# Making bf16 weights with casting DMAs from DRAM to DRAM instead of casts on VectorE and ScalarE

**Profiler page.** How to read it: one execution, slowest core, us unless ns; L and a number is a source line. 1 busy time by engine, 2 the same in 40 slices (tenths; PEclk the granted TensorE clock), 3 DMA queues, 4 the chain that set the end, 5 groups by cost and what they waited for, 6 DMA issues and landing times.

```text
span 3717.0 us, 37568 instructions; the slowest of 8 cores (3682.7 to 3717.0 us)
## 1 busy us (share of the span) xinstructions
PE 2528.0 (68%) x10048; PEld 979.1 (26%) x10048; DVE 2689.2 (72%) x1473; ACT 2191.2 (59%) x2905; POOL 2397.1 (64%) x760
## 2 busy tenths in 40 slices
PE   5883666766764666667755777677656665559999
PEld 2331222222221222222211222222212221114444
DVE  4111888888886889888866888888889999971111
ACT  5551777777764777777746766766555555541111
POOL 9102777767875777667756777777788888862222
PEclk9996777877886877878877888888778886659999
DMA  6648222333236332333333211111431112014443
GB/s 186 176 135 139 84 83 73 85 88 82 72 76 95 93 86 82 102 100 88 85 89 96 74 46 57 46 55 50 48 81 34 37 43 68 23 57 150 158 158 128
DMA packets 185221, 325.93 MB, mean 88 GB/s; under 512 B 79535, under 2 KB 96303, under 8 KB 181816
## 3 DMA queue, kind: packets, MB, share of 16 engines
q1 hardware_dynamic: 185016, 323.53, 32.0%
HBM read 226.87 MB, written 96.61 MB: 87 GB/s over the span
## 4 chain that ended last, share of the span: by engine, by line
PE 37%; DVE 25%; issue 15%; ACT 10%; DMA 6%; POOL 3%; another core or an unknown queue 2%; SPq 1%; DVEq 1%; ACTq 0%; POOLq 0%
DVE hb L656 22%; PE psf L965 12%; PE psf L1142 6%; PE psf L1009 5%; PE psf L1020 4%; POOL pbf L1198 3%; PE psf L983 3%; PE psf L1128 3%; ACT psf L826 3%; DMA brep<-b_sp 2%; ACT lnf L712 2%; PE psf L1044 1%; DMA cd_sp<-uc 1%; DMA xb<-x_tm 1%
## 5 line engine op out<-in xcount | busy, mean ns | idle before, releaser
L1198 POOL TENSOR_TENSOR pbf<-wu,brep 128x2048 bf16<-128x2048 bf16 x512 | 2084.5, 4074 | 768.7 <-DVE hb L656 683.7
L656 DVE TENSOR_TENSOR_SCAN hb<-psf,hst,pbf 128x1024 bf16<-128x1024 f32 x768 | 1751.0, 2332 | 235.7 <-ACT psf L826 175.9
L826 ACT ACTIVATE psf<-dl,aneg 128x1024 f32<-128x1024 f32 x1024 | 1138.2, 1116 | 682.9 <-DVE hb L656 675.5
L1020 PE MATMUL psf<-hb,idb 128*128 128x512 bf16 x2048 | 734.4, 464 | 1020.6 <-DVE hb L656 811.7
L656 DVE TENSOR_TENSOR_SCAN hb<-psf,pbf 128x1024 bf16<-128x1024 f32 x256 | 570.8, 2273 | 141.0 <-ACT psf L826 118.4
L965 PE MATMUL psf<-xh,win 128*128 128x512 bf16 x2048 | 575.0, 440 | 41.5 <-ACT lnf L712 26.3
L1020 PEld LDWEIGHTS psf<-hb,idb 128*128 128x128 bf16 x2048 | 171.2, 102 | 1473.1 <-issue 1378.0
L1009 PE MATMUL psf<-uc,wdt 128*128 128x512 bf16 x2048 | 512.7, 408 | 4.1 <-ACT bsb L769 4.1
L965 PEld LDWEIGHTS psf<-xh,win 128*128 128x128 bf16 x2048 | 225.7, 111 | 392.9 <-issue 230.6
L1009 PEld LDWEIGHTS psf<-uc,wdt 128*128 128x128 bf16 x2048 | 215.0, 105 | 297.3 <-issue 98.7
L678 DVE TENSOR_TENSOR uc<-psf,uc 128x512 f32<-128x512 f32 x64 | 44.3, 692 | 337.1 <-PE psf L1146 337.1
(11 more groups left out here) (74 smaller groups left out, 1872.3 us busy)
## 6 DMA issues: line engine op xcount, KB each, us to landing
win<-win_sp SPq DMA_DIRECT2D x48, 512.0 KB, 5.3
wdt<-wdt_sp SPq DMA_DIRECT2D x48, 512.0 KB, 5.2
wst<-wz_t SPq DMA_DIRECT2D x40, 512.0 KB, 5.6
sz_sp<-szo SPq DMA_DIRECT2D x128, 128.0 KB, 3.9
brep<-b_sp SPq DMA_DIRECT2D x16, 1024.0 KB, 36.9
szr<-sz_sp SPq DMA_DIRECT2D x64, 256.0 KB, 4.0
yb_sp<-yb SPq DMA_DIRECT2D x64, 256.0 KB, 3.5
brep<-yb_sp SPq DMA_DIRECT2D x32, 512.0 KB, 4.9
```

What stands on the lines that cost most here:

```text
L656: h.tensor_tensor_scan(hb[:, m % 8, :], dab[m % 2], pbf[:, m // 2 % 3, s % 2, :], 0.0 if c == 0 else hst[:, j, s:s + 1], ALU.mult, ALU.add ...
L826: h.activation(dab[m % 2], dl[:, q % 2, :], AF.Exp, scale=aneg[:, q % NJ, s:s + 1]).then_inc(a_da, 1)
L1020: x = h.matmul(yps[:, p * HT:(p + 1) * HT], idb[:], hb[:, m % 8, p * HT:(p + 1) * HT], start=(s == 0), stop=False)
L1198: h.tensor_tensor(pbf[:, m // 2 % 3], wu[:, q % 2, None, :].broadcast_to([128, 2, TS]), brep[:, 2 * k:2 * k + 2, :], ALU.mult).then_inc(g_ ...
```

**Starting point.**

| | before |
|---|---|
| time, median of 3 runs | 3729.61 us |
| the three runs | 3729.61, 3943.77, 3711.85 us |
| span of the profiled execution, slowest core | 3717.0 us |
| spans of the 8 cores | 3682.7 to 3717.0 us |
| busy: TensorE / VectorE / ScalarE / GpSimd | 68% / 72% / 59% / 64% |
| VectorE's scans (line 656), busy | 2321.8 us (1751.0 + 570.8) |
| VectorE idle before a scan, until an exponential of ScalarE (line 826) | 294.3 us (175.9 + 118.4) |
| GpSimd idle before a product, until a scan of VectorE | 683.7 us |
| DMA bytes moved | 325.93 MB, mean 88 GB/s |
| the same, mean of the first four 93 us slices | 186, 176, 135, 139 GB/s |
| float32 piece of `win_t` (1024 KB), issue to landing | 8.4 us |
| float32 piece of `wst` (512 KB), issue to landing | 5.6 us |
| broadcast of `b_sp` into `brep` (1024 KB), issue to landing | 36.9 us |

**Computes.**

```python
xn = _layernorm(x)
# recurrent branch, s: d_inner 2048, state 16
r = layernorm(xn) * gamma + beta
u, z = jnp.split(r @ in_proj_w, 2, axis=-1)          # 1024 -> 2 x 2048
u = silu(causal_conv1d(u, conv_w, 4 taps) + conv_b)
Bm = (u @ x_proj_w)[..., 16:]
delta = softplus(u @ dt_proj_w + dt_proj_b)          # 2048 -> 2048
h = h * exp(delta * A) + (u * delta) * Bm            # a scan over time
y = (h.sum(states) + u * D_param) * silu(z)
s = y @ out_proj_w + xn
# ffn branch, g
g = silu(tanh(((xn @ weight) @ aux_weight1) @ aux_weight2 + bias))
out = x + s * g
```

**Change tried.** The float32 weights are turned into bf16 scratch by DMAs that cast, issued by GpSimd, each with 1024 KB of float32 read from DRAM and 512 KB of bf16 written to DRAM: 16 for in_proj, 16 for dt_proj, 20 for the rest. Four of in_proj's are issued at the very start, twelve between the diagonals that GpSimd builds, and the other 36 in a row right before the negation of `aneg`. The tiles for TensorE are then loaded from scratch for all blocks, the first chunk's too, so each such load waits for its cast. Gone are the float32 staging loads, 18 casts on VectorE, 68 on ScalarE, the stores of the cast pieces, and SyncE's waits for them. The size of the ring for GpSimd's DMAs (`dynamic_dma_scratch_size=1024`) stays.

```diff
@@ sync
+                if i >= 2:
+                    filled(h, 1, "z", i - 2)
+                if i < NJ:
+                    h.wait_ge(d_wc[i], 16)
                 h.dma_start(out=win[:, i % 2].rearrange(
                     "p a k m -> p (a k m)"),
                     in_=win_sp[i % NJ]).then_inc(d_win[i % 2], 16)
...
-            for i in range(3):
-                load_w(i)
+            load_item(0)
+            load_item(1)
+
+            def load_wdt(d):
+
+                if d >= 2:
+                    filled(h, 1, "d", d - 2)
+                if d < NJ:
+                    h.wait_ge(d_dc[d], 16)
+                h.dma_start(out=wdt[:, d % 2].rearrange("p k m -> p (k m)"),
+                            in_=wdt_sp[d % NJ]).then_inc(d_wdt[d % 2], 16)
...
             for i in range(NJ):
-                h.wait_ge(v_cw, i + 1)
-                h.dma_start(out=win_sp[i], in_=win[:, i % 2].rearrange(
-                    "p a k m -> p (a k m)")).then_inc(d_wis[i % 2], 16)
-                if i + 3 < NJ + 2:
-                    load_w(i + 3)
                 if i:
+                    if i + 1 < NJ:
+                        load_item(i + 1)
                     store_sz(i - 1)
...
-                if q + 2 < NJ:
-                    stage(wdt_t[q + 2][:, 0:D])
-                if pieces(q):
-                    stage(wz_t[pieces(q)[0]])
...
+                if q + 2 < NQ:
+                    load_wdt(q + 2)
@@ vector
             for i in range(NJ):
-                cast(i)
...
-            cast(NJ)
-            cast(NJ + 1)
@@ scalar
-                        if q + 2 < NJ:
-                            conv_wdt(q, 0)
-                        if pieces(q):
-                            conv_wz(pieces(q)[0])
...
-                    if s == 9:
-                        if q + 2 < NJ:
-                            conv_wdt(q, 1)
-                        if pieces(q):
-                            conv_wz(pieces(q)[1])
@@ gpsimd
+            def narrow(dst, src, done):
+                h.dma_start(out=dst, in_=src).then_inc(done, 16)
+
+            for i in range(4):
+                narrow(win_sp[i], win_t[i], d_wc[i])
...
             for j in range(NJ):
+                if j + 4 < NJ:
+                    narrow(win_sp[j + 4], win_t[j + 4], d_wc[j + 4])
...
             h.wait_ge(a_c, 1)
+            for j in range(NJ):
+                narrow(wdt_sp[j], wdt_t[j], d_dc[j])
+            for a in range(20):
+                narrow(wz_sp[2 * a:2 * a + 2].rearrange(
+                    "a (p b) d -> (a p) (b d)", b=2),
+                    wz_t[2 * a:2 * a + 2].rearrange(
+                        "a (p b) d -> (a p) (b d)", b=2), d_wzs)
             an = aneg.rearrange("p j s -> p (j s)")
             h.tensor_scalar(an, an, -1.0, None, ALU.mult).then_inc(g_c, 1)
```

More of the change, by code:

```diff
@@ L158, in build_program @@
         lnf = sb("lnf", [128, 2, NK, 128])
-        wst = sb("wst", [128, D], F32)
-        wcb = sb("wcb", [128, D])
+        wst = sb("wst", [128, NJ * S], F32)
         bsb = sb("bsb", [S, 2, HT])
@@ L182, in build_program @@
             "p (n d) -> p n d", n=TT)
-        hbf = hb.rearrange("p s t -> p (s t)").bitcast(F32)
-        pbff = pbf.rearrange("p a b t -> p (a b t)").bitcast(F32)
-        wsg = [hbf[:, 0:2048], hbf[:, 2048:4096], pbff[:, 0:2048]]
         cda = uc[:, 1].rearrange("p j (i c) -> p j i c", i=8)
@@ L220, in build_program @@
         d_xns, d_xhs, d_xh = sems("d_xns"), sem("d_xhs"), sem("d_xh")
-        d_wi, v_cw = sems("d_wi", 3), sem("v_cw")
-        d_wis, d_win = sems("d_wis"), sems("d_win")
-        d_wds, d_wdt = sems("d_wds"), sems("d_wdt")
+        d_wc, d_dc = sems("d_wc", NJ), sems("d_dc", NJ)
+        d_win, d_wdt = sems("d_win"), sems("d_wdt")
         g_cd, d_cds, d_cd = sem("g_cd"), sem("d_cds"), sem("d_cd")
-        d_wst, a_wz, d_wzs = sem("d_wst"), sem("a_wz"), sem("d_wzs")
+        d_wzs = sem("d_wzs")
         d_fbs, d_fb = sem("d_fbs"), sem("d_fb")
@@ L250, in lnf_of @@
             return n % 2 if n < TT else 1
-        def pieces(q):
-            return [p for p in (2 * (q - NJ), 2 * (q - NJ) + 1) if 0 <= p < 40]
         @blk.sync
@@ L260, in _ @@
                            (msk, msk_t), (fbx[0:3, 0:D], fb_t),
-                           (wst[:, 0:NJ * S], xpw_t)):
+                           (wst, xpw_t)):
                 h.dma_start(out=t[:] if src is not fb_t else t,
@@ L265, in _ @@
                         in_=alog_t).then_inc(c_ld, 16)
-            def load_w(i):
-                h.dma_start(out=wsg[i % 3], in_=win_t[i] if i < NJ else
-                            wdt_t[i - NJ]).then_inc(d_wi[i % 3], 16)
             def load_x(n):
@@ L328, in load_item @@
             def load_item(i):
-                filled(h, 1, "z", i - 2)
-                h.wait_ge(d_wis[i % 2], 16 * 8)
+                if i >= 2:
+                    filled(h, 1, "z", i - 2)
+                if i < NJ:
+                    h.wait_ge(d_wc[i], 16)
                 h.dma_start(out=win[:, i % 2].rearrange(
@@ L373, in _ @@
             store_ln(2 * TT - 1)
[L374 to L377, removed]
+            load_wdt(0)
+            load_wdt(1)
             store_b(0)
@@ L389, in _ @@
             load_cd(NJ)
[L391 to L401, removed]
             nxt = NJ + 1
@@ L468, in _ @@
                         h.wait_ge(p_ud, (NCH - 1) * NJ)
-                        h.wait_ge(d_wzs, 16 * 40)
+                        h.wait_ge(d_wzs, 16 * 20)
                         for k in range(NK):
@@ L544, in _ @@
             h.tensor_copy(xp3.rearrange("p j s -> p (j s)"),
-                          wst[:, 0:NJ * S]).then_inc(v_c, 1)
+                          wst[:]).then_inc(v_c, 1)
             def stats(n, src):
@@ L566, in norm @@
                 i.then_inc(v_nm, 1)
[L568 to L577, removed]
             for n in range(TT + 1):
@@ L835, in keep @@
                              AF.Copy).then_inc(a_hs, 1)
[L837 to L845, removed]
             def ffn_w_out(m):
@@ L852, in ffn_w_out @@
                                  main[p], AF.Copy).then_inc(e_b[p], 1)
[L854 to L858, removed]
             for q in range(NQ):
@@ L957, in in_proj @@
                 if p == 0 and kind == "u":
[L958 to L961, removed]
+                    h.wait_ge(d_win[i % 2], 16 * (i // 2 + 1))
+                    if i >= NJ:
                         h.wait_ge(d_xh, 16 * (i // NJ))
@@ L999, in dt_proj @@
                 if p == 0:
[L1000 to L1005, removed]
+                    h.wait_ge(d_wdt[d % 2], 16 * (d // 2 + 1))
                 read_out(h, p, "v", c * NJ + NJ - 1)
```

**Effect.** The edit cost 3.2% of the run time.

| | before | after |
|---|---|---|
| time, median of 4 runs each | 3736.53 us | 3845.46 us |
| ratio after to before | | 1.0316, 95% interval 1.0249 to 1.0383 |
| span of the profiled execution | 3717.0 us (core 3) | 3842.0 us (core 6) |
| first broadcast of `b_sp` issued (end of the first stage), this core | 292.6 us | 502.4 us |
| the same, all 8 cores | 289.8 to 293.7 us | 497.2 to 505.0 us |

The change made the kernel 3.2% slower, 118 us by the ratio (93 to 143). The ratios, and the medians from here on, leave out executions in which the cores of a die ran longer at a lower granted clock; of those in the table that leaves medians of 3729.61 and 3844.51 us.

What follows compares the result with a forecast made beforehand. The prediction took TensorE to set the pace in the first stage and VectorE in the scan part. With 45 us gained and 35 us lost, it forecast 10 us faster, 3720 us, between 3650 and 3840.

Steps and rivals of the forecast that it cites:

- which leaves room for nearly all of it before 310 us if a cast runs like a plain transfer: First stage and broadcasts: DMA engines busy 0.63 and 0.80 could fit nearly all 52 MB read and 26 MB written.
- The term of 25 us: Loss forecast for slower broadcasts and a late negation, which the first exponential needs: 25 us.
- The start: First in_proj tiles make a round trip through DRAM and four casts compete with loads of x: 10 us lost.
- The gain: Scan part: step 0 wait, waits at chunk changes and ScalarE's 68 casts, 15 us each, together 45 us gained.
- The wait at step 0: First dt_proj piece staged behind the store of the diagonals, 48.3 us; removing it was to give 15 us.
- The waits at the chunk changes: Two waits for staged pieces, 56.1 us, where broadcasts are awaited as well; removal was to give 15 us.
- The 68 casts of 1.04 us: 71 us of ScalarE in the scan part; a cast can sit right before an awaited exponential: 15 us gained.
- VectorE's 16 casts in the first stage: 1.2 us each where TensorE sets the pace; their removal was to give nothing.
- The other side: Casting DMAs at half the plain load's rate or slower, GpSimd at a full ring, scans 130 us late: about 3830 us.

**Why the prediction was wrong.**

I forecast 3720 us, a gain of 10 us from 45 us gained and 35 us lost; the median rose by 109 us (3736.53 to 3845.46; 118 us by the ratio), outside the range. (A ratio below is to the kernel before, measured with the same run; the first stage ends when the first broadcast is issued.)

**The main cause.** GpSimd issues 52 casting DMAs in rows in the first stage, where TensorE needs SyncE's transfers for each block, and the two queues share the DMA engines, largely by turns: from 160 to 280 us 769 cast packets passed beside 770 of SyncE's, with 94.2% of the engines' time for the former and 3.6% for the latter. A 128 KB store then landed after 60.8 us instead of 3.2. The first stage grew from 293 to 502 us. With 49 of the 52 casts left out, and no float32 staging either, it ended at 288 to 291 us on six cores and the kernel took 3640.2 us (0.9821 of before); with the 16 of in_proj and two others kept it ended at 358 us and the kernel took 3716.7 us (1.0007). With all 52 kept but spread, most of them one a block or one a step, it ended at 326 to 334 us and took 3695.9 us (0.994). The Trainium skill's page "DMA: Bandwidth & Descriptors" says, under "Queues, rings and completion order", that a DMA engine goes round the queues that have work and switches between them at packet boundaries; the 769 beside 770 packets agree, though between 40 and 60 us the numbers were far apart (see what stays open).

**The step that failed: "which leaves room for nearly all of it before 310 us if a cast runs like a plain transfer; slower broadcasts and a late negation cost 25 us".** The condition held: a cast took 4.65 us of all engines for the 1024 KB it reads, and the 52 together 242 us. I then treated the idle share of the DMA engines (0.63 busy between 100 and 160 us before the change) as room that others could fill at no cost. Three things were missed. The room was too small: with 49 casts left out the engines were busy for 0.37 of the first 290 us, which leaves 183 us, less than 242. One late store of z holds up ScalarE's next write to the same buffer, and with it TensorE: ScalarE stood 111.9 us for such stores between 140 and 320 us. And a share is not a turn: with packets of 32 KB and 4.63 us against ones of 0.05 to 0.2 us, equal turns leave the small ones next to nothing. With padded rows, which break the casts into packets of 2 to 4 KB at unchanged bytes, the first stage ended at 421 us instead of 502 and the time fell to 3760.6 us (1.0121 of before). The term of 25 us measured 144 us (502.4 us, and 358.4 with 34 later casts left out). From the first matmul on, about half of this goes with smaller packets: that stretch took 380 us, 307 with padded rows, and 234 with the 34 left out.

**The start, "10 us", measured 67 us** (the first stage ended at 358.4 us with the in_proj casts, 291.4 without). The first in_proj matmul moved from 57.6 to 122.9 us. I counted four casts in competition with the loads of x, but GpSimd went on to issue one with every diagonal, each 5 to 7 us, while a cast takes 4.65 us of the engines. So the row did not end before about 99 us. Here smaller packets helped little (114 us); the engines were full, with a share of 0.93 to 1.00 in that run: 75 us of casts (16 times 4.65) within the first 100. With one cast at the start and the others spread, all of them done, the matmul came at 60.4 us.

**The gain, "together 45 us", measured 67 us (39 to 94) with 49 casts left out, and 84 us by the steps of the trace after the change** (slowest cores; by the medians of the eight cores 3024 us before and 2946 after, 78 us). The interval alone would allow the 45 us; the traces do not. One part was too small, one too large. The wait at step 0, put at 15 us, was about right with 17 to 21 (122.2 us from broadcast to first store, then 105.7 with three casts and ScalarE's copies, and 101.3 after the change). The waits at the chunk changes, put at 15 us because the broadcasts are awaited there as well, gave 52 to 57 over three intervals: the piece waited behind the broadcasts in the queue, so its wait came after theirs and not beside it. And in step 31 SyncE stood 13.2 us for a piece's cast before it could go on to the broadcasts. The 68 casts of 1.04 us, put at 15 us, gave nothing that shows: with 68 copies of that size put back the kernel took 3643.3 us (0.9829), without them 3640.2 (0.9821), with some 39 us open either way. The traces are finer: the 31 intervals after the first store of y, with 58 copies in them, took 1472 to 1483 us on the eight cores, and without copies, after the change, 1479 to 1485. That VectorE's 16 casts in the first stage give nothing was right: two blocks take 27.2 us with and without them.

**The other side, named with 3830 us, was near in time and wrong in cause.** It had casts at half the rate of a plain load and GpSimd standing at a full ring, with the scans 130 us late. But a cast took 4.65 us of the engines, and the ring was full only for the last three issues, for 3.4 to 4.5 us each, and GpSimd's negation ran at 160 us while the first scan came at 522 us:

```profile
149.55 0.49 POOL L1067 DMA_DIRECT2D wz_sp<-wz_t  x1 [3.38 <-issue]
154.56 0.49 POOL L1067 DMA_DIRECT2D wz_sp<-wz_t  x1 [4.52 <-issue]
159.59 0.49 POOL L1067 DMA_DIRECT2D wz_sp<-wz_t  x1 [4.54 <-issue]
160.10 0.86 POOL L1100 TENSOR_SCALAR aneg<-aneg 128x256 f32<-128x256 f32 x1
511.34 2.12 POOL L1110 TENSOR_TENSOR wu<-dl,uc 128x1024 bf16<-128x1024 f32 x1 [350.38 <-DVE dl L569]
```

(GpSimd's timeline after the change.) The negation was ready 350 us before GpSimd's first product, which waited for VectorE's `dl`, late with the whole first stage.

**What stays open.** Between 40 and 60 us, by my count of the packet records, SyncE's queue passed 427 packets beside 103 of the casts (379 and 55 of data), far from one for one. Why the turns were unequal there wasn't tried. The run with padded rows also had a larger ring, GpSimd stood 172 us between its casts and so spread the last of them to 318.6 us, and its first stage still ended 63 us after that of the kernel without the later casts; I read this as the engines being full (share 1.01 from 160 to 280 us), without a run that isolates it. With 32 of the casts issued one a step, the 64 steps took some 27 us longer than with three casts and ScalarE's copies (medians of eight cores, 2977 and 2950 us); through which waits is not shown. Nor is it shown why a packet of a cast takes longer in a row than alone (last section).

**What to carry to other kernels.**

- Free DMA bandwidth is not free time. Before bulk transfers are put on a second queue, look at the packet sizes on both: if turns are by packet, a queue of 1 KB rows beside one of 32 KB packets gets a few per cent of the engines, and small stores and loads on the critical path wait behind the big packets. Give the bulk queue rows of similar size, or issue its transfers one at a time: one cast a block cost the first stage nothing that shows, five in a row cost 26 us, and 32 casts at one a step cost the steps some 27 us.
- A short cast on an engine that does not set the pace is worth nothing when removed; the wait for its staged input can be worth twenty times as much (23.25 us of VectorE beside a cast of 1.04 us), above all where that load is queued behind broadcasts. Look at what the load stands behind, not at the cast.

**What the runs showed of the hardware.**

A casting DMA from DRAM to DRAM of 1024 KB in and 512 KB out took 4.65 us of the 16 engines, as the mean of 52 casts mostly in rows. In the kernel where they are spread, the packets of a lone cast between 160 and 230 us took 2.5 to 2.9 us, and those of the five in a row at 243 us up to 4.8 us. The 16 in_proj casts landed there 7.6 us after their issue (median), beside 8.4 us for a plain load of 1024 KB before. With both sides contiguous a cast was 16 packets of 32 KB, and with padded rows packets of a row, again at 6.3% of the span in all.

In the kernel with the casts moved into the steps, two of the eight cores had a lower granted clock in the first stage at the same work. Busy time in stretches, first core 0, then core 4:

```profile
160.00:220.00 60.00, 52.99 (x244) 23.47 (x247) 5.88 (x10) 33.18 (x68) 0.00 (x0) 0.94 0.28 94
```

```profile
160.00:220.00 60.00, 54.83 (x226) 23.12 (x225) 5.88 (x10) 30.09 (x60) 0.00 (x0) 0.79 0.22 69
```

At 0.79 two blocks took 30.3 us and at 0.94 27.2 us, which put the broadcasts of these two cores at 387 to 389 us instead of 369 to 374. What lowered the clock on them was not tried.
